# Silu on ScalarE for two gates in a fused GNN and Mamba kernel, and its loop unrolled

### What does this kernel compute?

```python
xz = jnp.einsum('bld,ed->ble', x, W_in)
u, z = jnp.split(xz, 2, axis=-1)
u_pad = jnp.pad(u, ((0, 0), (D_CONV - 1, 0), (0, 0)))
u = sum((u_pad[:, k:k + u.shape[1], :] * conv_w[:, k] for k in range(D_CONV))) + conv_b
u = jax.nn.silu(u)
dbc = jnp.einsum('bld,ed->ble', u, W_xproj)
dt, B_ssm, C_ssm = jnp.split(dbc, [DT_RANK, DT_RANK + D_STATE], axis=-1)
delta = jax.nn.softplus(jnp.einsum('blr,dr->bld', dt, W_dt) + b_dt)
A = -jnp.exp(A_log)
def step(h, ins):
    d_t, B_t, C_t, u_t = ins
    dA = jnp.exp(d_t[..., None] * A)
    h = dA * h + (d_t * u_t)[..., None] * B_t[:, None, :]
    y_t = jnp.einsum('bds,bs->bd', h, C_t)
    return (h, y_t)
...
y = y.transpose(1, 0, 2) + u * Dp
y = y * jax.nn.silu(z)
return jnp.einsum('bld,ed->ble', y, W_out)
```

### Which lines change?

`u` and `z` are gated by one Silu on ScalarE, from the bank in PSUM straight into `u2` and `sz2`; Tanh, the tiles between and the product on VectorE go, and so do the factors on the weights. The Silu of `u` stands where its Tanh stood, and that of `z` too. The loop is unrolled in full.

```diff
-U_TAPS, U_TANH, U_GATE = 1, 2, 2
+U_TAPS, U_SILU = 1, 2
...
 AT_Z = (26, 27, 28, 29)
+Z_SILU = (27, 28, 29, 30)
...
-    for i in range(2, 4):
-        one(i // 2, i % 2)
-    with eng.Fori(2, G // 2) as j:
-        one(j, 0)
-        one(j, 1)
-    for i in range(G, G + 3):
+    for i in range(2, G + 3):
         one(i // 2, i % 2)
...
-                fn(wf[:, 2 * use:2 * use + 2, :], wf_bank(use), ACT.Copy, scale=0.25).then_inc(s_kept, 1)
+                fn(wf[:, 2 * use:2 * use + 2, :], wf_bank(use), ACT.Copy).then_inc(s_kept, 1)
...
-                if n - U_TANH in AT_U:
-                    p = AT_U.index(n - U_TANH)
+                if n - U_SILU in AT_U:
+                    p = AT_U.index(n - U_SILU)
                     act.wait_ge(conv_mm, NU * g.n + p + 1)
-                    wait(act, u2_done, NU * g.n + p)
-                    fn(uth[:, :, :], pb[:, :, :], ACT.Tanh, scale=0.5).then_inc(u_tanh, 1)
+                    fn(u2[:, g.par, 2 * p:2 * p + 2, :], pb[:, :, :], ACT.Silu).then_inc(u2_done, 1)
...
-                if n - 1 in AT_Z:
-                    p = AT_Z.index(n - 1)
-                    act.wait_ge(z_mm, NU * g.n + p + 1)
-                    wait(act, z_done, NU * g.n + p)
-                    fn(zth[:, :, :], z_bank(p), ACT.Tanh, scale=0.5).then_inc(z_tanh, 1)
+                for p in range(NU):
+                    if n == Z_SILU[p]:
+                        act.wait_ge(z_mm, NU * g.n + p + 1)
+                        if p == 0:
+
+                            wait(act, out_mm, g.n - 1)
+                        fn(sz2[:, g.par, 2 * p:2 * p + 2, :], z_bank(p), ACT.Silu).then_inc(z_done, 1)
...
-            nc.vector.tensor_scalar(wx[:, :, :], wx[:, :, :], 0.5, None, ALU.mult).then_inc(s_prep, 1)
...
-            def proj(g, n):
-                if n - 1 in AT_Z:
-                    p = AT_Z.index(n - 1)
-                    dve.wait_ge(z_tanh, NU * g.n + p + 1)
-                    if p == 0:
-                        wait(dve, out_mm, g.n - 1)
-                    stt(sz2[:, g.par, 2 * p:2 * p + 2, :], zth[:, :, :], 1.0,
-                        z_bank(p), ALU.add, ALU.mult).then_inc(z_done, 1)
-                if n - U_GATE in AT_U:
-                    p = AT_U.index(n - U_GATE)
-                    dve.wait_ge(u_tanh, NU * g.n + p + 1)
-                    stt(u2[:, g.par, 2 * p:2 * p + 2, :], uth[:, :, :], 1.0, pb[:, :, :],
-                        ALU.add, ALU.mult).then_inc(u2_done, 1)
```

More of the change, by code:

```diff
@@ L87, in stage_group, with bodies @@
     return None if isinstance(g.n, int) and not 0 <= g.n < G else g
-def bodies(eng, body):
+def bodies(body):
     def one(j, h, **kind):
@@ L166, in build @@
         u_sb = sb("u_sb", [P, 2, W])
-        uth = sb("uth", [P, 2, W])
-        zth = sb("zth", [P, 2, W])
         u2 = sb("u2", [P, 2, C, W])
@@ L232, in build @@
         conv_mm = sem("conv_mm")
-        u_tanh = sem("u_tanh")
         u2_done = sem("u2_done")
         z_mm = sem("z_mm")
-        z_tanh = sem("z_tanh")
         z_done = sem("z_done")
@@ L291, in build @@
         N_CONST = 8
-        N_PREP = 15
+        N_PREP = 14
         N_WIN = F * (2 * DI // 512)
@@ L423, in body @@
                     part_out(du_dram, du, du_out[1], slice(2, C))
-            bodies(sp_eng, body)
+            bodies(body)
             sp_eng.wait_ge(out_stored, 16 * G)
@@ L669, in body @@
                         proj(pr, n)
-            bodies(pe, body)
+            bodies(body)
         @block.scalar
@@ L845, in body @@
                            yp[:, 1, :, :].rearrange("p a w -> p (a w)"), ACT.Copy).then_inc(out_added, 1)
-            bodies(act, body)
+            bodies(body)
         @block.vector
@@ L863, in _ @@
             tt(bv[:, :], col("w5b", 0, F), col("u5b", 0, F), ALU.add).then_inc(s_prep, 1)
-            dve.wait_ge(s_prep, 9)
+            dve.wait_ge(s_prep, 8)
             nc.vector.tensor_scalar(bz[:, :], bz[:, :], 0.5, None, ALU.mult).then_inc(s_prep, 1)
@@ L869, in _ @@
             for k in range(2, K):
-                dve.wait_ge(s_prep, 10 + k)
+                dve.wait_ge(s_prep, 9 + k)
                 tt(ksum[:, :], ksum[:, :], ident[:, k * CD:(k + 1) * CD], ALU.add).then_inc(s_prep, 1)
@@ L1015, in body @@
                         split_cu()
-                    if pr:
-                        proj(pr, n)
                     if pr and n in AT_CAP:
@@ L1021, in body @@
                         times_c(sc, n)
-            bodies(dve, body)
+            bodies(body)
         @block.gpsimd
@@ L1093, in body @@
                         rstd_of(1, 2 * gn.n + 2)
-            bodies(pool, body)
+            bodies(body)
 def kernel(**inputs):
```

### Where does the old version spend its time?

The page is one execution under the profiler, slowest core; times in us unless marked ns, Lnnn a source line. Parts: engine busy times, 40 slices in busy tenths (PEclk is TensorE's granted clock), DMA queues, the critical chain, the costliest instruction groups (busy, mean ns, idle before and its releaser), DMA issues.

```text
span 4240.6 us, 66175 instructions
## 1 busy us (share of the span) xinstructions
PE 3640.0 (86%) x21344; PEld 2471.8 (58%) x21344; DVE 3635.1 (86%) x3013; ACT 2705.0 (64%) x6083; POOL 3669.4 (87%) x1868
## 2 busy tenths in 40 slices
PE   6788888988888899888898888898888889988864
PEld 4565655666655566665565655566655556655532
DVE  2179999898889989898998988899898998989898
ACT  2366666665666666666666666666666766666664
POOL 0089998898989989999998988899899998989898
PEclk9999999999999999999999998999999999999876
DMA  2043444343444334344434344434344433434342
GB/s 100 13 106 97 108 103 106 82 103 96 103 100 108 93 90 108 98 101 100 107 89 103 89 108 102 99 89 104 89 107 103 108 94 91 108 96 103 97 112 55
DMA packets 404373, 410.19 MB, mean 97 GB/s; under 512 B 42237, under 2 KB 390654, under 8 KB 403488
## 3 DMA queue, kind: packets, MB, share of 16 engines
q1 hardware_dynamic: 404000, 405.48, 38.3%
HBM read 320.38 MB, written 76.55 MB: 94 GB/s over the span
## 4 chain that ended last, share of the span: by engine, by line
POOL 56%; issue 19%; PE 13%; DVE 7%; ACT 4%; POOLq 1%; DMA 0%; DVEq 0%; SPq 0%; ACTq 0%
POOL dbu L1059 36%; POOL hs L1076 14%; PE gb L466 4%; POOL delta L1065 3%; DVE hs L979 3%; DVE dA L979 3%; PE pb L561 2%; ACT dA L818 1%; POOL du L1067 1%; PE yp L638 1%; PE yp L624 1%; PE pb L534 1%; DVE hc L989 1%; POOL rstd L1046 1%; PE pb L584 1%
## 5 line engine op out<-in xcount | busy, mean ns | idle before, releaser
L1059 POOL TENSOR_TENSOR dbu<-du,bc 128x1024 f32<-128x1024 f32 x1024 | 2408.2, 2360 | 303.3 <-DVE hs L979 229.0
L818 ACT ACTIVATE dA<-d,par 128x256 f32<-128x256 f32 x4096 | 1709.8, 467 | 753.4 <-DVE hc L989 510.3
L979 DVE TENSOR_TENSOR_SCAN dA<-dA,dbu 128x1024 f32<-128x1024 f32 x640 | 1463.1, 2286 | 113.4 <-POOL dbu L1059 69.1
L979 DVE TENSOR_TENSOR_SCAN hs<-dA,dbu 128x1024 f32<-128x1024 f32 x384 | 877.1, 2284 | 89.4 <-PE yp L624 55.4
L1076 POOL TENSOR_TENSOR hs<-hs,bc 128x1024 f32<-128x1024 f32 x384 | 906.5, 2361 | 1.1 <-DVE hs L979 1.1
L989 DVE TENSOR_TENSOR hc<-dA,bc 128x1024 f32<-128x1024 f32 x640 | 782.4, 1222 | 25.7 <-DVE dA L979 6.1
L534 PE MATMUL pb<-xnT,win 128*128 128x256 f32 x1536 | 455.1, 430 | 173.8 <-ACT xnT L762 169.6
L561 PE MATMUL pb<-u_sb,cw 128*128 128x256 f32 (+3 forms) x2048 | 499.2, 391 | 35.4 <-ACT u_sb L769 34.9
L534 PEld LDWEIGHTS pb<-xnT,win 128*128 128x128 f32 x1536 | 300.6, 214 | 287.0 <-issue 217.9
L561 PEld LDWEIGHTS pb<-u_sb,cw 128*128 128x128 f32 x2048 | 384.9, 197 | 135.0 <-ACT u_sb L769 75.7
L624 PE MATMUL yp<-hc,ksum 128*32 128x256 f32 x5120 | 420.4, 402 | 13.8 <-DVE hc L989 11.2
(11 more groups left out here) (143 smaller groups left out, 4594.4 us busy)
## 6 DMA issues: line engine op xcount, KB each, us to landing
du<-du_rows SPq DMA_DIRECT2D x1024, 128.0 KB, 3.2
d<-d_rows SPq DMA_DIRECT2D x1024, 128.0 KB, 2.8
bc<-bc_rows SPq DMA_DIRECT2D x256, 128.0 KB, 2.9
d_rows<-delta SPq DMA_DIRECT2D x32, 768.0 KB, 3.8
du_rows<-du SPq DMA_DIRECT2D x32, 768.0 KB, 6.6
xin<-in_x SPq DMA_DIRECT2D x32, 256.0 KB, 6.7
x1b<-x SPq DMA_DIRECT2D x32, 256.0 KB, 2.9
du_rows<-du SPq DMA_DIRECT2D x32, 256.0 KB, 2.1
```

The source lines that it names most:

```text
L818: last = fn(dA[:, n % 2, r, :], d4[:, qt % 2, c % CQ * R + r, :], ACT.Exp, scale=col("alog", n * R + r))
L979: nc.vector.tensor_tensor_scan(dst, a, dbu[:, n % 2, :, :].rearrange("p s w -> p (s w)"), 0.0, ALU.mult, ALU.add).then_inc(scanned, 1)
L1059: tt(dbu[:, n % 2, :, :], du4[:, qt % 2, c % CQ * R:c % CQ * R + R, :], bc[:, g.par, 0, q, :].unsqueeze(1).to_broadcast([P, R, W]), ALU.mu ...
```

### How long did it take before?

| | before |
|---|---|
| median of three runs | 4252.91 us |
| profiled execution, its own time | 4242.37 us |
| its span | 4240.6 us |
| POOL (GpSimd) busy | 3669.4 us (87%) |
| PE (TensorE) busy | 3640.0 us (86%) |
| DVE (VectorE) busy | 3635.1 us (86%) |
| ACT (ScalarE) busy | 2705.0 us (64%) |

### Faster or slower?

| | before | after |
|---|---|---|
| median of the runs | 4253.76 us (4243.81 to 4255.49, 4 runs) | 4310.78 us (4310.46 to 4312.66, 4 runs) |
| profiled span | 4240.6 us | 4308.5 us |
| ACT busy | 2705.0 us (64%) | 3352.6 us (78%) |
| DVE busy | 3635.1 us (86%) | 3497.5 us (81%) |
| POOL busy | 3669.4 us (87%) | 3669.5 us (85%) |

The account below looks back on a forecast made before the run. No single engine was taken to bound the kernel: POOL (87%) and DVE (86%) hand scan steps back and forth. 4253 us, plus 16 for loads less VectorE's relief, minus 5 for unrolling, gave 4264 us, range 4130 to 4380.

Parts of the forecast that it names:

- The loads' cost per group: On ACT, 16 table loads of 1.28 us per group, 20.5 us, mostly fitting its idle time; 3.2 us per group lost.
- one gap behind a gate of `u`: On ACT, Tanh at 2049.05, exponentials at 2050.90; with loads these start at about 2052.2, 1.3 us late.
- five of eight sites: Gates where exponentials follow at once on ACT: half the delay, 0.65 us, counted at each, 3.2 us per group lost.
- The relief of VectorE: Eight products per group leave DVE, at most 8.0 us; POOL stays slower around z, so a third, 2.7 us, is gained.
- Unrolling: Writing out the group loop leaves the work in place; no more than -5 us.
- sums over four groups: DVE's products cost 22.5 us, 5.6 per group; its idle time ahead of them, for Tanh, 9.6 us, 2.4 per group.
- The prediction's sum: Whole kernel: -2.7 + 3.2 = +0.5 us per group, 16 us over 32 groups, and -5 us for unrolling: 4264 us.
- strongest way to end faster: Silu shares Exp's set or loads hide in waits; 4 us of DVE's 8 return per group: 4125 us; faster 0.40.

### Why was the prediction right in its direction, and where its steps missed?

**What made the kernel slower: ScalarE's table loads.** In the traces ScalarE (ACT) runs a table load ahead of nearly every Silu and another ahead of the exponentials behind it, 1.283 us each, and none between Tanh and Exp. So Silu is in another set of tables than Exp, and each of eight Silus per group brings two loads. The changed kernel has 565 loads where the one before has 65: 500 more, 641 us. With Tanh in Silu's place and everything else as changed, which leaves the gate's value wrong, it took 4160.46 us instead of 4310.78: the loads cost 150 us there. With the loop left as it was, Silu alone took the kernel from 4252.97 to 4314.25 us on one chip, 61 us or 1.43%, which is all of the measured slowdown of 57 us. Most of the loads are hidden: ACT idled 753.4 us ahead of its exponentials before and 229.9 us after.

**The loads' cost per group was taken too small.** The prediction looked at one gap behind a gate of `u`, counted half of its 1.3 us delay at five of eight sites, a number that no row gave, and had 3.2 us per group. With the products on VectorE kept and the loop written out, the loads cost 208 us (4370.38 - 4162.17), 6.5 us per group over 32 groups, twice that. What was missed is that z's four Silus stand in four successive steps. They lie between the load for Ln and the activation that writes `xnT`, both once per group. There ACT had 17.04 us of work in 24.64 us; with eight loads more it has 27.77 us, which no longer fits, and the stretch grew to 28.2 and 30.0 us in turn. Over 30 groups that is 133 of the 149 us by which the changed kernel is slower than the kernel before with its loop written out. Silu for z alone cost 98 us, u's four 51 us more. The delays at single sites were the wrong measure where sites are so close that ACT never catches up. No run moved z's Silus together or apart, so what fewer switches would give back is not shown. The Trainium skill's page "ScalarE: Activation LUTs" (section "Table sets: the hidden batching unit") advises to batch activation calls by set and not by function. The traces agree: with eight switches more and the products kept, z's stretch grew by 4.8 us, from 24.6 to 29.4. The same page of the Trainium skill, section "What ACT_TABLE_LOAD costs", puts a load at about 1283 ns and a switch at about 2.66 us, with a drain of 1.38 us. The mean of the loads here agrees, 1283 ns, but the drain does not show: in the kernel with Silu for z alone a load starts at 2117.74, behind an activation that ended at 2117.72, and Silu starts at 2119.04, 1.30 us after the load did.

**The relief of VectorE was sized somewhat too large, and it depends on the loads.** The prediction credited 2.7 us of VectorE's 8.0 us per group. Under the loads the relief was worth 60 us (4370.38 us with Silu and the product kept, 4310.78 us without the product), 1.9 us per group, because VectorE otherwise waits for a late activation before its product (318 us of such waits with Silu, 95 us with Tanh). Without the loads, with Tanh and the loop written out, the whole kernel shows almost none of it: 4162.17 us with the products, 4160.46 us without. There most groups became 1.3 us shorter, and nine became 3.5 us longer while TensorE's mean granted clock over a stretch of them was 0.79 instead of 0.94.

**Unrolling was called worth at most 5 us, and alone it is worth 81 us.** The kernel before with only its loop written out took 4162.17 us against 4243.18. The bodies are the same, but at each of 13 turns of the loop a group took 3 to 6 us more between the activations that write `xnT` and `dt_sb`. The prediction never looked at the group where the loop turns: its rows in order of time stand at 2049 to 2091 us, without a turn, and its sums over four groups had two turns inside that nothing set apart. In the trace of before the turn was there to read: at 12 of the 13 turns ACT idles 3.5 to 4.5 us ahead of exponentials with "issue" as the releaser, where in a group without a turn it waits 1.9 us for VectorE.

**The two parts do not add.** Unrolling gives 81 us with Tanh, but only 3 us with Silu (4314.25 to 4310.78). Silu costs 149 us in the written-out kernel and 61 us in the looped one. (Differences of about 10 us between chips stand in these numbers, and the 3 us cannot be told from nothing.) The prediction's sum had +0.5 us per group and -5 us; the parts, each measured with the other left out, would be +61 and -81, a kernel 20 us faster, and the truth is 57 us slower. That the forecast of 4264 us had the right sign was luck. It had the loads at about 102 us (measured 208), the relief at 86 us (measured 60) and unrolling at 5 us (measured 81). With unrolling alone sized rightly, its own sum would have given 4188 us, a faster kernel. Its strongest way to end faster, 4125 us with the loads hidden or absent, is 35 us from what the kernel does without them, 4160 us, but by another path: it had 128 us from VectorE's relief, where the runs have 2 us from the relief and 81 us from the loop.

**Why the loop's turn costs nothing once ACT has the loads, and what stays open.** With the loop, ACT stands still for 1.91 us behind xnT; with the loop written out it waits there for TensorE instead, 2.43 us against 0.41, and its next activation, which writes `u_sb`, starts 4.56 and 4.57 us behind xnT. So the hole fills a wait. In the kernel before, this activation starts 5.81 us behind xnT at the turn shown; with Tanh and the loop written out it starts 4.3 to 4.9 us behind. Of the longest turn's 6.3 us about half goes with the hole: at another turn with the same hole (3.67 against 3.62 us) the tail's eight matmuls took 1.89 instead of 3.62 us, and the group was 3.2 us longer instead of 6.3. What the holes are, why ACT's is shorter in the changed kernel, and why TensorE's granted clock falls at some turns just where the tail's matmuls stand, no run shows.

### What carries over to other kernels?

Count the table loads of an activation before its instruction: a function from another set, put singly between exponentials, costs two loads each time, and what is exposed is seen by adding up ACT's work over the stretch where such sites are densest. Look at one turn of a loop in the trace before you call unrolling free or worthless. Add up a dense stretch before you forecast: here 7.6 us were free and 10.3 us of loads came. And where a change has two parts, measure each with and without the other, since a gain of 81 us can vanish behind a new bottleneck.

### What did the runs show of the hardware?

- A table load does not wait for what the next activation waits for. In the changed kernel a load began at 1999.49 us and ended at 2000.77, and its Silu began only at 2001.01, released by TensorE; and ahead of u's activation 95.0 us of waiting shrank to 14.8 us, since the loads lie in it.
- TensorE's granted clock can take back a gain elsewhere, and the traces do not show why it falls. In the kernel with Tanh straight from the bank, TensorE did the same rows in the same order, each within 0.1 us of its place, for 10 us behind dt_sb in a long and in a short group. Then eight matmuls with `adj_sb` took 2.07 us in one (at 685.02 us) and 1.16 us in the other (at 2157.30 us), and eight with `w3s` a little later 3.78 us (at 690.89 us) and 1.99 us (at 2160.86 us), about the ratio of the two levels, 1.2 and 2.4 GHz. Ahead of the fall there was the same short idle time in both, 0.62 and 0.61 us.
- A turn of the loop shows on several engines at once. In the kernel before, ACT stood still for 3.62 us behind a turn, and VectorE for 3.31 us: its next scan began 5.71 us behind xnT, against 2.31 us in a group without a turn. The profile names POOL's product as the releaser, but POOL's products began at the same distances from xnT in both groups (0.74 and 3.04 us), so it was not late. In the changed kernel with the loop, VectorE's idle time at the same place, 3.88 us, is put down to "issue".
- The kernels with the loop moved 3.31 MB on the queue whose kind is "instruction" (q8), those with it written out 2.74 MB. Whether the holes at the turns are waits for these transfers, no run shows.
